# Attention of a graph network on one core: high and low operands in one matmul of 265 columns, with parts of the next aggregation among its tiles

## Chip, cores and metric

The kernel runs on one core of a Trainium2 chip. The metric is the device time of one launch in microseconds (us); lower is better.

## What is computed

Four graph layers are applied to x (4096 x 128) with a dense 0/1 matrix adj (4096 x 4096, float32 in memory). Each layer normalises the rows, applies relu and adds the layer's result to x. The attention is the first layer, a mean aggregation the second.

```python
h = jnp.maximum(_layernorm(x), 0.0)
# layer 0: attention over the neighbours, 4 heads of 32
xp = (h @ W).reshape(n, 4, 32)
e = (s_i[:, None, :] + s_j[None, :, :]) * scale + ((1.0 - adj) * -1e9)[:, :, None]
x = x + einsum('ijh,jhd->ihd', softmax(e, axis=1), xp).reshape(n, 128)
# layer 1: mean aggregation
h = jnp.maximum(_layernorm(x), 0.0)
x = x + h @ W_self + (adj @ h / clip(adj.sum(1), 1)) @ W_neigh
# layer 2: x = x + gru(relu((adj @ h) @ W_msg.T + b_msg), h)
# layer 3: hyperbolic layer, again around adj @ (...)
```

## The kernel before

The nodes are cut into 32 tiles of 128 rows, and four tiles make a group, so there are eight groups. The matrix adj comes in as fp8, one DMA of 512 KB (as fp8) for each tile of rows, issued by GpSimd, and stays in SBUF for all four layers. In the attention the softmax is separable, so each tile of output rows is 32 steps over the source tiles, and a step is two matmuls into the same PSUM bank: 133 columns of high parts (128 values, 4 denominators, a column of ones for the degree), and 132 columns of low parts. Tiles alternate over eight banks, VectorE divides four finished tiles by their denominators, adds them to x and normalises them, and the fp16 high and low parts of the result are the operands `hs_a` of the next layer. That layer aggregates eight column groups, each 64 matmuls of 512 columns (`aggregate(s, first, end)` does the matmuls `first` to `end` of group `s`). After the last attention tile 56 of the 64 matmuls of group 0 run while VectorE finishes the last group, decides whether a general path for unusual data is needed (the flag), and scales and splits the weight matrices (`w16`), for which the layer's first transposes wait.

Of the kernel before, what the change touches and what calls it, by code (L numbers as in the profile page):

```python
# [38 lines left out]
EARLY = 3  # L39
FIRST_TILES = 4  # L40
# [31 lines left out]
def build_graph_stack(nc, x_rows, adj_pieces, proj, consts0, matrices, vectors, p1_rows, out_rows):  # L72
# [8 lines left out]
    with ExitStack() as ctx:  # L81
# [96 lines left out]
        def pair(i, part):  # L178
# [11 lines left out]
        mhalf_wide = mhalf[:, 0:1].to_broadcast([P, NT // 2])  # L190
        top, topall = small[:, 232:241], small[:, 241:250]
        ext, extall = small[:, 211:220], small[:, 220:229]
# [3 lines left out]
        ones_col = small[:, 48:49]  # L196
        odd, wide = small[:, 208:209], small[:, 209:210]
# [26 lines left out]
            "sq0_ready", "var0_ready", "rs0_ready", "pwa_ready", "ext_ready", "extall_ready", "spread_ready", "spreadall_ready", "shift_ready", "w_ready", "whi_ready", "wlo_ready", "y_ready", "hi0_ready", "op0_ready",  # L224
# [10 lines left out]
        x_in = [sem(f"x_in{g}") for g in range(NG)]  # L235
# [100 lines left out]
        def _(dve):  # L336
# [37 lines left out]
            v.memset(log_split, math.log(SPLIT))  # L374
            me.link(v.memset(phalf, 0.5))
            v.memset(small[:, 49:50], 0.0).then_inc(S["consts_set"], 1)

            def centred(g):

                sums = mean[:, g * TG:(g + 1) * TG]  # L380
                rows = x[:, g * TG:(g + 1) * TG, :]
                dve.wait_ge(x_in[g], 16)
# [20 lines left out]
            def variances(half, groups):  # L403

                dve.wait_ge(S["sq0_ready"], groups)
                cols = rs[:, half * NT // 2:(half + 1) * NT // 2]
                v.tensor_scalar(cols, cols, 1.0 / D, EPS_LN, ALU.mult, ALU.add).then_inc(S["var0_ready"], 1)

            for g in range(NG):
# [9 lines left out]
                if g == 5:  # L419
                    variances(0, NG // 2)  # L420
                if g >= 2:
                    projected(g - 2)
            variances(1, NG)
# [38 lines left out]
            dve.wait_ge(S["spreadall_ready"], 1)  # L462
            me.link(v.tensor_tensor(rden[:, 0:4], extall[:, 0:4], extall[:, 4:8], ALU.add))
            me.link(v.tensor_reduce(wide, rden[:, 0:4], AX.X, ALU.max))
            me.link(v.tensor_scalar(wide, wide, WIDE_SPREAD / SCALE, None, ALU.is_gt))

            me.link(v.tensor_scalar(rden[:, 4:5], extall[:, 8:9], (60000.0 / SPLIT) ** 2 / D, None, ALU.is_gt))
            me.link(v.tensor_tensor(wide, wide, rden[:, 4:5], ALU.max))
            dve.wait_ge(S["c0_in"], 16)
            me.step(copy(ident16[:], ident[:]))  # L470


            def attend(g, prev):
# [20 lines left out]
                dve.wait_ge(S["acc_read"], g + 1)  # L494
                me.link(v.tensor_tensor(x[:, group_of(g), :], x[:, group_of(g), :], xn, ALU.add))
                statistics(g)
                high_operand(g, 0, xn)
# [15 lines left out]

            attend(0, None)
            with dve.Fori(1, NG - 1) as g:
                me.loop(g - 1, 4 + 2 * TG + 1 + TG - 1)
                attend(g, g - 1)
            me.end(NG - 2)
            attend(NG - 1, NG - 2)

            def general_attention():
# [84 lines left out]
                dve.wait_ge(turn, TURN_END + 1)  # L606


            me.link(v.tensor_reduce(odd, deg[:], AX.X, ALU.min))
            me.link(v.tensor_scalar(odd, odd, 0.5, None, ALU.is_lt))  # L610
            v.tensor_tensor(odd, odd, wide, ALU.max).then_inc(S["odd_ready"], 1)
            dve.wait_ge(S["odd_sum"], 1)
            v.tensor_scalar(flag, bank[4][0:1, 0:1], 0.5, None, ALU.is_gt).then_inc(S["flag_ready"], 1)
# [9 lines left out]
            me.link(v.tensor_scalar(topall, topall, 1e-30, 1.0 / W_TOP, ALU.max, ALU.mult))  # L623
            me.link(v.reciprocal(w_scale, topall))
            for m in range(NM):
                me.step(v.tensor_scalar(raw[:, m, :], raw[:, m, :], w_scale[:, m:m + 1], None, ALU.mult))
            me.settle()
            me.link(copy(w16[:, 0, :, :], raw[:, 0:NM, :]))
            me.step(v.tensor_tensor(w16[:, 1, :, :], raw[:, 0:NM, :], w16[:, 0, :, :], ALU.subtract))
            me.step(v.tensor_scalar(w_unsplit, topall, 1.0 / SPLIT, None, ALU.mult))  # L630
            me.step(copy(w_unscale, topall))
            me.step(v.tensor_scalar(ih_scale, w_scale[:, M_HR:M_HZ + 1], SPLIT, None, ALU.mult))
            me.step(v.tensor_scalar(b_hn, w_scale[:, M_HN:M_HN + 1], SPLIT, None, ALU.mult))
            me.link(v.reciprocal(deg[:], deg[:]))

            me.step(v.tensor_scalar(deg[:], deg[:], w_unscale[:, M_NEIGH:M_NEIGH + 1], None, ALU.mult))
            me.step(v.tensor_tensor(b_hn, b_hn, b_hh[:, 2:3], ALU.mult))
            me.step(v.tensor_tensor(brz, b_ih[:, 0:2], b_hh[:, 0:2], ALU.add))

            for i in range(2):  # L640
                me.step(v.tensor_scalar(tile(w_ih, i), raw[:, M_IH + i, :], ih_scale[:, i:i + 1], None, ALU.mult))
            me.step(copy(tile(w_ih, 2), raw[:, M_IH + 2, :]))
            for b, y2 in ((b3e, y2e), (b3l, y2l)):
                me.link(v.tensor_tensor_reduce(out=junk, in0=b, in1=b, scale=1.0, scalar=0.0, op0=ALU.mult,
                                               op1=ALU.add, accum_out=y2))
            v.memset(small[:, 51:52], 0.0).then_inc(S["w16_ready"], 1)
# [273 lines left out]
        def _(pool):  # L920
# [9 lines left out]

            for it in range(AHEAD):
                fetch(it)
# [6 lines left out]
            def first_deviations(half):  # L939
                cols = rs[:, half * NT // 2:(half + 1) * NT // 2]  # L940
# [4 lines left out]
            for it in range(AHEAD, AHEAD + 4):  # L945
                fetch(it)
            first_deviations(1)
            pool.wait_ge(S["ext_ready"], 1)
            q.partition_all_reduce(extall[:, 0:4], ext[:, 0:4], P, bass.bass_isa.ReduceOp.max).then_inc(S["extall_ready"], 1)
            for it in range(AHEAD + 4, NT):  # L950
# [3 lines left out]
            with pool.Fori(0, NG - 1) as g:  # L954
                inverse_deviation(g, 0)
            pool.wait_ge(S["top_ready"], 1)
            q.partition_all_reduce(topall, top, P, bass.bass_isa.ReduceOp.max).then_inc(S["topall_ready"], 1)
            inverse_deviation(NG - 1, 0)
# [48 lines left out]
        def _(act):  # L1007
# [65 lines left out]
            with act.If(general > 0):  # L1073
# [5 lines left out]
                act.wait_ge(S["turn"], TURN_END + 1)  # L1079

# [451 lines left out]
```

## Time and profile before

| | |
|---|---|
| time, median of 3 runs | 638.98 us (638.64 to 639.72) |
| profiled execution | 639.87 us |
| its span on the core | 638.1 us |
| TensorE busy | 570.4 us (89%) |
| VectorE busy | 339.5 us (53%) |
| ScalarE busy | 217.9 us (34%) |
| GpSimd busy | 99.9 us (16%) |
| DMA moved | 27.03 MB, of it 16.78 MB adj |

```profile
span 638.1 us, 12600 instructions
PE   2519999999898999999999999899899899999990
DVE  2655233333436433333323766867867755477777
PEclk9978999999999999999999999999999999999995
DMA  8999999999700000000000000000000001101000
GB/s 131 172 135 108 108 108 109 108 108 109 74 4 2 0 1 1 1 0 1 2 1 0 17 2 16 17 1 16 17 1 16 17 18 66 34 35 49 18 34 33
```

The span is cut into 40 slices of 16 us. A digit is the busy share of a slice in tenths, PEclk the granted TensorE clock in tenths of full speed, DMA the busy share of the 16 DMA engines, and GB/s what they moved, counted as written. The attention's matmuls lie in slices 3 to 11.

### The profile page before, as it was taken

Reading aid. Unit: us, or ns where it says so; the run is one execution under the profiler, and the core shown is the slowest. Engines: PE = TensorE matmul, PEld = TensorE weight load, DVE = VectorE, ACT = ScalarE, POOL = GpSimd, SP = SyncE. Lnnn points to the kernel's source line nnn. Section 1 sums busy time; section 2 is a strip of 40 time slices with the busy share of each in tenths; the row PEclk is TensorE's granted clock in tenths of the full one; section 3 lists DMA queues with packets and bytes.
Section 4 is the critical chain, followed back from the end, with each engine's and each line's share of the span. In section 5 each row is a group of like instructions: output and inputs, shape, how many; then the busy total and the mean of one; then the engine's idle time right before and its main releaser. Section 6 shows DMA issues by size and latency. Waiting matters only on the chain.

```text
span 638.1 us, 12600 instructions
## 1 busy us (share of the span) xinstructions
PE 570.4 (89%) x4596; PEld 354.5 (56%) x4596; DVE 339.5 (53%) x1478; ACT 217.9 (34%) x588; POOL 99.9 (16%) x104
## 2 busy tenths in 40 slices
PE   2519999999898999999999999899899899999990
PEld 2419999999844555555444544444444444554540
DVE  2655233333436433333323766867867755477777
ACT  3522000000000111111132676776766773523432
POOL 5345000000000000000001112112111110321311
PEclk9978999999999999999999999999999999999995
DMA  8999999999700000000000000000000001101000
GB/s 131 172 135 108 108 108 109 108 108 109 74 4 2 0 1 1 1 0 1 2 1 0 17 2 16 17 1 16 17 1 16 17 18 66 34 35 49 18 34 33
DMA packets 14084, 27.03 MB, mean 42 GB/s; under 512 B 1104, under 2 KB 1744, under 8 KB 14032
## 3 DMA queue, kind: packets, MB, share of 16 engines
q0 software_dynamic: 8704, 16.78, 26.2%
q1 hardware_dynamic: 5328, 9.51, 4.3%
q8 instruction: 38, 0.62, 0.4%
q14 instruction: 14, 0.11, 0.1%
HBM read 72.43 MB, written 4.19 MB: 120 GB/s over the span
## 4 chain that ended last, share of the span: by engine, by line
PE 59%; DVE 17%; ACT 9%; issue 6%; DMA 4%; POOL 2%; DVEq 1%; SPq 1%; another core or an unknown queue 0%; ACTq 0%
PE acc L1416 33%; PE acc L1233 10%; PE acc L1234 10%; DMA x<-x_rows 4%; ACT w L1058 3%; PE acc L1267 3%; POOL region_st L924 1%; DVE region_st L737 1%; DVE region_st L734 1%; PE acc L1260 1%; ACT region_st L1133 1%; PE acc L1274 1%; PE acc L1352 1%; ACT L1064 1%; DVE region_st L689 1%
## 5 line engine op out<-in xcount | busy, mean ns | idle before, releaser
L1416 PE MATMUL acc<-adj,hs_a 128*128 128x512 fp8e4 x1024 | 229.2, 379 | 0.6 <-DVE hs_a L801 0.3
L1416 PEld LDWEIGHTS acc<-adj,hs_a 128*128 128x128 f16 x1024 | 98.9, 98 | 112.7 <-issue 1.4
L1233 PE MATMUL acc<-region_op,adj 128*128 128x133 f16 x1024 | 126.3, 224 | 14.9 <-issue 11.6
L1234 PE MATMUL acc<-region_op,adj 128*128 128x132 f16 x1024 | 126.3, 223 | 0.0
L1416 PE MATMUL acc<-adj,region_op 128*128 128x512 fp8e4 x512 | 119.6, 379 | 0.0
L1233 PEld LDWEIGHTS acc<-region_op,adj 128*128 128x128 fp8e4 x1024 | 101.2, 99 | 15.7 <-issue 11.8
L1234 PEld LDWEIGHTS acc<-region_op,adj 128*128 128x128 fp8e4 x1024 | 101.1, 99 | 0.0
L1416 PEld LDWEIGHTS acc<-adj,region_op 128*128 128x128 f16 x512 | 49.0, 98 | 54.8 <-issue 4.0
L924 POOL TENSOR_TENSOR region_st<-region_st,small 128x4 f32<-128x4 f32 (+1 forms) x39 | 45.0, 1153 | 213.4 <-ACT w L1058 140.0
L924 POOL TENSOR_TENSOR rs<-rs,small 128x4 f32 (+2 forms) x26 | 30.1, 1159 | 302.2 <-DVE rs L359 262.4
L1040 ACT ACTIVATE hs_a<-rowbuf 128x512 f32 x8 | 5.0, 630 | 124.2 <-DVE rowbuf L365 124.2
L652 DVE SCALAR_TENSOR_TENSOR region_st<-acc,region_st 128x512 f16<-128x512 f16 (+1 forms) x16 | 11.1, 692 | 57.7 <-ACT region_st L1054 53.7
L1047 ACT ACTIVATE hT<-acc 128x1024 f16<-128x1024 f16 x16 | 16.4, 1022 | 51.5 <-PE acc L1260 51.5
L486 DVE TENSOR_SCALAR deg<-acc (+1 forms) x8 | 1.3, 162 | 53.5 <-PE acc L1234 53.1
L1040 ACT ACTIVATE region_op<-region_st 128x512 f32 x8 | 5.0, 630 | 66.8 <-DVE region_st L365 66.8
L1267 PE MATMUL acc<-region_st 128*128 128x128 f16 x288 | 20.0, 220 | 7.3 <-ACT region_st L1115 7.2
L1267 PEld LDWEIGHTS acc<-region_st 128*128 128x128 f16 x288 | 16.9, 98 | 15.9 <-ACT region_st L1115 10.3
L929 POOL DMA_DIRECT2D adj<-adj_pieces x32 | 23.5, 770 | 0.8 <-POOLq L1525 0.8
L365 DVE TENSOR_SCALAR region_st<-x,mean,rs 128x128 f32 (+1 forms) x64 | 17.8, 342 | 10.1 <-POOL rs L924 9.8
L1058 ACT ACTIVATE w<-region_st 128x128 uint8<-128x128 f32 x64 | 19.0, 297 | 11.9 <-DVE region_st L737 11.7
L352 DVE BATCH_NORM_STATS2 small<-x 128x6 f32 (+1 forms) x96 | 20.8, 280 | 1.0
L1190 PE MATMUL acc<-ident,region_op 128*128 128x128 f32 x32 | 6.6, 342 | 15.7 <-DVE region_op L388 12.5
(232 smaller groups left out, 700.5 us busy)
## 6 DMA issues: line engine op xcount, KB each, us to landing
adj<-adj_pieces POOLq DMA_DIRECT2D x32, 512.0 KB, 61.2
x<-x_rows SPq DMA_DIRECT2D x8, 256.0 KB, 16.9
p_rows<-rowbuf SPq DMA_DIRECT2D x8, 256.0 KB, 2.0
region_op<-p_rows SPq DMA_DIRECT2D x8, 256.0 KB, 3.2
out_rows<-x SPq DMA_DIRECT2D x7, 256.0 KB, 2.0
region_st<-matrices SPq DMA_DIRECT2D x1, 768.0 KB, 29.1
out_rows<-x SPq DMA_DIRECT2D x2, 128.0 KB, 1.7
region_op<-proj SPq DMA_DIRECT2D x1, 132.0 KB, 3.0
```

Source lines behind the costliest of these rows:

```text
L352: me.step(v.bn_stats(st[:, t, :], x[:, tile_of(g, t), :].rearrange("p a d -> p (a d)")))
L365: last = v.tensor_scalar(dst(t), x[:, tile_of(g, t), :].rearrange("p a d -> p (a d)"), mean[:, tile_of(g, t)], rs[:, tile_of(g, t)], ALU.s ...
L652: v.scalar_tensor_tensor(aT16[:, 1, :], src, 1.0 / SPLIT, aT16[:, 0, :], ALU.mult, ALU.subtract).then_inc(S["aT_ready"], 1)
L924: return q.tensor_tensor(dst, src, half, ALU.pow)
L929: pool.dma_start(dst, src).then_inc(adj_in[it], 16)
L1040: a.activation(hs[:, group_of(g), 0, :], src, func).then_inc(S["hi_ready"], 1)
L1047: a.activation(hT16, tr16, ACT.Copy).then_inc(S["pre_hT"], 1)
L1058: last = a.activation(tile(junk8, t), src(t), ACT.Square, scale=scale, accum_out=sums[:, t:t + 1])
L1233: mm(bank[it % (2 * TG)][:, 0:HI], adj8[:, it, jt, :], op0[:, jt, 0:HI], start=(jt == 0), stop=False)
L1234: last = mm(bank[it % (2 * TG)][:, 0:LO], adj8[:, it, jt, :], op0[:, jt, HI:OPW], start=False, stop=(jt == NT - 1))
L1267: last = mm(tile(dst, t), srcT[:, part, t * D:(t + 1) * D], w16[:, other, m, :], start=(part + other == 0), stop=(part == 1))
L1416: last = mm(dst, hs[:, jt, part, :], adj8[:, c * TG:(c + 1) * TG, jt, :], start=(k == 0), stop=(k == 2 * NT - 1))
```

## The change

- An attention step is one matmul of 265 columns instead of two; the high part and the low part land side by side in the bank, and VectorE adds them when it empties it. The tiles use four banks (4 to 7), so each group waits until VectorE has read the one before.
- Banks 0 and 1 are thus free for the next layer during the attention. From the third group on, eight matmuls of `aggregate(0, ...)` run before each group's tiles, 48 in all; after the last tile come 8 more, then 44 of group 1, and the general path's flag is read behind those. The transposes and small products of groups 0 and 1 move to later steps.
- The weights are scaled and split between the attention's groups 1 and 2 instead of at its end.
- x comes in five DMAs instead of eight, and GpSimd issues no DMA of adj until the third of them (half of x) has landed. The first layer's deviations are taken in three batches instead of two.
- The maximum of the attention's source scores over the partitions is taken by a transpose, a reduction and a matmul with a diagonal instead of GpSimd's all-reduce.
- In the last layer two steps of the last aggregation move from matmuls 28 and 34 to 8 and 14.

```diff
@@ -37,6 +37,8 @@
 WORK = 3 * PIECE
 AHEAD = 12
 EARLY = 3
+PIECES = ((0, 1), (1, 2), (2, 4), (4, 6), (6, 8))
+BATCHES = ((0, 4), (4, 7), (7, 8))
 FIRST_TILES = 4
 
...
 
         @block.sync
         def _(sp):
-            def fetch_x(g):
-                sp.dma_start(x[:, g * TG:(g + 1) * TG, :], x_rows[:, g * TG:(g + 1) * TG, :]).then_inc(x_in[g], 16)
+            def fetch_x(i):
+                t0, t1 = PIECES[i][0] * TG, PIECES[i][1] * TG
+                sp.dma_start(x[:, t0:t1, :], x_rows[:, t0:t1, :]).then_inc(x_in[i], 16)
 
             fetch_x(0)
+            sp.dma_start(ident[:], consts0).then_inc(S["c0_in"], 16)
             sp.dma_start(pw, proj).then_inc(S["proj_in"], 16)
-            sp.dma_start(ident[:], consts0).then_inc(S["c0_in"], 16)
-            for g in range(1, NG):
-                fetch_x(g)
+            for i in range(1, len(PIECES)):
+                fetch_x(i)
             sp.dma_start(raw.rearrange("p m d -> p (m d)"), matrices).then_inc(S["c1_in"], 16)
             sp.dma_start(vec, vectors).then_inc(S["c2_in"], 16)
...
+            variances(2)
             projected(NG - 1)
             dve.wait_ge(S["xp_read"], NG)
-            dve.wait_ge(S["rs0_ready"], 2)
+            dve.wait_ge(S["rs0_ready"], len(BATCHES))
             rs_b = rs[:].rearrange("p (t a) -> p t a", a=1).to_broadcast([P, NT, HEADS])
             me.link(v.tensor_tensor(w[:], w[:], rs_b, ALU.mult))
             v.tensor_reduce(ext[:, 0:4], w[:].rearrange("p t h -> p h t"), AX.X, ALU.max).then_inc(S["ext_ready"], 1)
             me.link(v.tensor_reduce(ext[:, 4:8], w[:].rearrange("p t h -> p h t"), AX.X, ALU.min))
             v.tensor_scalar(ext[:, 4:8], ext[:, 4:8], -1.0, None, ALU.mult).then_inc(S["spread_ready"], 1)
             me.step(v.memset(op0[:, :, D + HEADS:HI], 1.0))
+            dve.wait_ge(S["extT_full"], 1)
+            me.link(v.tensor_reduce(rden[0:4, 0:1], bank[7][0:4, 0:P], AX.X, ALU.max))
+            v.tensor_scalar(rden[0:4, 4:8], ident[0:4, 0:4], rden[0:4, 0:1], None, ALU.mult).then_inc(S["diag_ready"], 1)
             dve.wait_ge(S["extall_ready"], 1)
-            top_b = extall[:, 0:4].rearrange("p (a h) -> p a h", a=1).to_broadcast([P, NT, HEADS])
+            me.step(copy(extall[:, 0:4], bank[7][:, P:P + 4]))
+            top_b = bank[7][:, P:P + 4].rearrange("p (a h) -> p a h", a=1).to_broadcast([P, NT, HEADS])
...
                     low_operand(prev, 0, xn, hs_a)
-                if last:
-
-                    dve.wait_ge(S["c1_in"], 16)
-                    me.link(v.tensor_scalar(magnitude.bitcast(u32), raw[:, 0:NM, :].bitcast(u32), 0x7FFFFFFF, None, ALU.bitwise_and))
-                    v.tensor_reduce(top, magnitude, AX.X, ALU.max).then_inc(S["top_ready"], 1)
                 dve.wait_ge(S["acc_full"], (g + 1) * TG)
-                sums = acc[:, bass.ds(g % 2 * TG, TG), :] if not isinstance(g, int) else acc[:, g % 2 * TG:(g % 2 + 1) * TG, :]
+                sums = acc[:, TG:2 * TG, :]
                 me.step(v.tensor_scalar(deg[:, group_of(g)].rearrange("p (t a) -> p t a", a=1), sums[:, :, D + HEADS:HI],
                                         1.0, None, ALU.mult))
-                me.link(v.tensor_scalar(rden.rearrange("p (t h) -> p t h", h=HEADS), sums[:, :, D:D + HEADS],
-                                        1e-12, None, ALU.max))
+                rd = rden.rearrange("p (t h) -> p t h", h=HEADS)
+                me.step(copy(rd, sums[:, :, HI + D:OPW]))
+                me.link(copy(xn, sums[:, :, HI:HI + D]))
+                me.step(v.tensor_tensor(rd, rd, sums[:, :, D:D + HEADS], ALU.add))
+                v.tensor_tensor(xn, xn, sums[:, :, 0:D], ALU.add).then_inc(S["acc_read"], 1)
+                me.settle()
+                me.link(v.tensor_scalar(rden, rden, 1e-12, None, ALU.max))
                 me.link(v.reciprocal(rden, rden))
-                num = sums[:, :, 0:D].rearrange("p t (h d) -> p t h d", d=HD)
+                num = xn.rearrange("p t (h d) -> p t h d", d=HD)
                 rb = rden.rearrange("p (t h a) -> p t h a", h=HEADS, a=1).to_broadcast([P, TG, HEADS, HD])
-                v.tensor_tensor(xn.rearrange("p t (h d) -> p t h d", d=HD), num, rb, ALU.mult).then_inc(S["acc_read"], 1)
                 dve.wait_ge(S["acc_read"], g + 1)
...
@@ -511,11 +532,39 @@
                                        ALU.max, ALU.subtract).then_inc(S["hs_ready"], 1)
                 dve.wait_ge(S["hs_ready"], g + count + 1)
 
+            def prepare_weights(me):
+
+                dve.wait_ge(S["c2_in"], 16)
+                dve.wait_ge(S["topall_ready"], 1)
+                me.link(v.tensor_scalar(floor, topall, 1e-30, 1.0 / W_TOP, ALU.max, ALU.mult))
...
             attend(0, None)
-            with dve.Fori(1, NG - 1) as g:
-                me.loop(g - 1, 4 + 2 * TG + 1 + TG - 1)
+            attend(1, 0)
+            spread_is_wide()
+            prepare_weights(me)
+            with dve.Fori(2, NG - 1) as g:
+                me.loop(g - 2, 8 + 2 * TG + 1 + TG - 1)
                 attend(g, g - 1)
-            me.end(NG - 2)
+            me.end(NG - 3)
             attend(NG - 1, NG - 2)
 
...
+                prepare_weights(Steps(dve, S["gen_step"]))
+
...
-
-
-            dve.wait_ge(S["c2_in"], 16)
-            me.step(v.tensor_scalar(deg[:], deg[:], 1.0, None, ALU.max))
-            dve.wait_ge(S["topall_ready"], 1)
...
@@ -928,6 +950,7 @@
                 dst = adj[:].bitcast(fp8)[:, it, :, :].rearrange("p (a j) n -> p a (j n)", a=2)
                 pool.dma_start(dst, src).then_inc(adj_in[it], 16)
 
+            pool.wait_ge(x_in[2], 16)
...
-                pool.wait_ge(S["var0_ready"], half + 1)
-                power(cols, cols, mhalf_wide).then_inc(S["rs0_ready"], 1)
-
-            first_deviations(0)
...
-            for it in range(AHEAD + 4, NT):
+            def first_deviations(i):
...
+                half = mhalf[:, 0:1].to_broadcast([P, (BATCHES[i][1] - BATCHES[i][0]) * TG])
+                power(cols, cols, half).then_inc(S["rs0_ready"], 1)
+
+            for i in range(len(BATCHES)):
+                first_deviations(i)
+            for it in range(AHEAD, NT):
                 fetch(it)
...
             early_projection(NG - 1)
+            pe.wait_ge(S["ext_ready"], 1)
+            nc.tensor.transpose(bank[7][0:4, 0:P], ext[:, 0:4], ident[:]).then_inc(S["extT_full"], 1)
+            pe.wait_ge(S["diag_ready"], 1)
+            mm(bank[7][:, P:P + 4], ones_row, rden[0:4, 4:8], start=True, stop=True).then_inc(S["extall_ready"], 1)
...
@@ -1230,8 +1254,7 @@
             def attend(it, jts):
 
                 for jt in jts:
-                    mm(bank[it % (2 * TG)][:, 0:HI], adj8[:, it, jt, :], op0[:, jt, 0:HI], start=(jt == 0), stop=False)
-                    last = mm(bank[it % (2 * TG)][:, 0:LO], adj8[:, it, jt, :], op0[:, jt, HI:OPW], start=False,
+                    last = mm(bank[TG + it % TG][:, 0:OPW], adj8[:, it, jt, :], op0[:, jt, :], start=(jt == 0),
                               stop=(jt == NT - 1))
                 return last
 
...
-            for it in range(FIRST_TILES, NT):
-                tile_is_in(it)
-                if it % TG == 0 and it >= 2 * TG:
-                    pe.wait_ge(S["acc_read"], it // TG - 1)
-                attend(it, range(NT)).then_inc(S["acc_full"], 1)
-
-
             def split_transposes(src):
...
             FIRST, SECOND, THIRD, FOURTH = range(2 * NG, 2 * NG + 4)
 
-            both_zero = {10: own_transposes, 16: own_self, 24: neighbours}
+            AHEAD_1 = 44
+            both_zero = {45: own_transposes, 50: own_self, 57: neighbours}
+            both_one = {20: own_transposes, 30: own_self, 34: neighbours}
             ball_steps = {FOURTH: {36: (norms, FIRST), 37: (norms, SECOND), 40: (bottom, FIRST), 41: (bottom, SECOND)},
                           FOURTH + 1: {48: (norms, THIRD), 49: (norms, FOURTH), 52: (bottom, THIRD), 53: (bottom, FOURTH)},
                           FOURTH + 3: {12: (norms, FOURTH + 1), 13: (norms, FOURTH + 2),
                                        18: (bottom, FOURTH + 1), 19: (bottom, FOURTH + 2)},
-                          FOURTH + 4: {28: (norms, FOURTH + 3), 34: (bottom, FOURTH + 3)}}
+                          FOURTH + 4: {8: (norms, FOURTH + 3), 14: (bottom, FOURTH + 3)}}
 
             def aggregate(s, first, end):
...
+                    if s == 2 and k in both_one:
+                        both_one[k](1)
+                    if k and s not in (0, 1, 2) and s <= FIRST and k in after[(s - 1) // NG + 1]:
                         after[(s - 1) // NG + 1][k](s - 1)
                     if k in late and NG <= s - 2 < 2 * NG - 1:
                         late[k](s - 2)
                     if k in back and NG <= s - 1 < 2 * NG - 1:
                         back[k](s - 1)
-                    if s and k in own[layer]:
...
+                    if s > 1 and k in own[layer]:
                         own[layer][k](s)
-                    if (c == 0 or s in (SECOND, THIRD, FOURTH)) and jt % TG == 0 and part == 0:
+                    if (c == 0 or s in (1, SECOND, THIRD, FOURTH)) and jt % TG == 0 and part == 0:
                         pe.wait_ge(S["hs_ready"], (layer - 1) * NG + jt // TG + 1)
                     last = mm(dst, hs[:, jt, part, :], adj8[:, c * TG:(c + 1) * TG, jt, :],
                               start=(k == 0), stop=(k == 2 * NT - 1))
@@ -1419,16 +1439,23 @@
                     last.then_inc(S["agg_full"], 1)
 
 
-            pe.wait_ge(S["acc_read"], NG - 1)
-            aggregate(0, 0, 36)
-            pe.wait_ge(S["acc_read"], NG)
+            for it in range(FIRST_TILES, NT):
+                if it % TG == 0:
+                    if it >= 2 * TG:
+                        aggregate(0, 2 * it - 4 * TG, 2 * it - 2 * TG)
+                    pe.wait_ge(S["acc_read"], it // TG)
+                tile_is_in(it)
+                attend(it, range(NT)).then_inc(S["acc_full"], 1)
+            aggregate(0, 48, 56)
+            aggregate(1, 0, 24)
             pe.wait_ge(S["odd_ready"], 1)
-            mm(bank[4][0:1, 0:1], odd, ones_col, start=True, stop=True).then_inc(S["odd_sum"], 1)
-            aggregate(0, 36, 56)
+            mm(bank[3][0:1, 0:1], odd, ones_col, start=True, stop=True).then_inc(S["odd_sum"], 1)
+            aggregate(1, 24, AHEAD_1)
             pe.wait_ge(S["flag_ready"], 1)
             general = pe.value_load(flag, min_val=0, max_val=1)
             with pe.If(general > 0):
 
+                mm(bank[1].rearrange("p (a b) -> p a b", a=TG), hs_a[:, 0, 0, :], adj8[:, 0:TG, 0, :], start=False, stop=True)
                 mm(bank[0].rearrange("p (a b) -> p a b", a=TG), hs_a[:, 0, 0, :], adj8[:, 0:TG, 0, :], start=False, stop=True)
                 turn = S["turn"]
                 pe.wait_ge(turn, 1)
...
+                aggregate(1, 0, AHEAD_1)
             aggregate(0, 56, 2 * NT)
-            for s in range(1, 2 * NG):
+            aggregate(1, AHEAD_1, 2 * NT)
+            for s in range(2, 2 * NG):
                 aggregate(s, 0, 2 * NT)
```

## Rows read from the trace of the kernel before

**Rows 1.** Busy time by stretch: PE, PEld, DVE, ACT, POOL, then PEclk, DMA share, GB/s.

```profile
0.00:8.00 8.00, 0.64 (x3) 0.56 (x3) 2.07 (x12) 2.56 (x9) 6.91 (x14) 1.00 0.72 108
...
80.00:120.00 40.00, 40.00 (x667) 40.00 (x665) 16.17 (x67) 2.06 (x4) 3.04 (x3) 1.00 1.06 108
```

**Rows 2.** PE's waits from 40 to 200 us: total, times, longest.

```profile
PE acc L1233 <- DMA adj<-adj_pieces: 3.3, 4, 0.9
```

**Rows 3.** Chain that ended last, start and duration: the last attention tile, and VectorE's branch.

```profile
172.75 0.76 another core or an unknown queue
173.55 0.23 PE acc L1233
...
187.14 3.72 issue
```

**Rows 4.** Timeline of PE after the last attention tile.

```profile
177.42 7.93 PE L1416 MATMUL acc<-adj,hs_a 128*128 128x512 fp8e4 x36
...
197.65 0.62 PE L1260 MATMUL acc<-ident,hs_a 128*128 128x128 f16 x8 [2.94 <-DVE small L646]
```

More of the change, by code:

```diff
@@ L189, in build_graph_stack @@
         mhalf, phalf = small[:, 4:8], small[:, 8:12]
-        mhalf_wide = mhalf[:, 0:1].to_broadcast([P, NT // 2])
         top, topall = small[:, 232:241], small[:, 241:250]
+        floor = scr[:, 199:208]
         ext, extall = small[:, 211:220], small[:, 220:229]
@@ L196, in build_graph_stack @@
         ones_col = small[:, 48:49]
+        ones_row = hT[0:4, 0:P]
         odd, wide = small[:, 208:209], small[:, 209:210]
@@ L234, in build_graph_stack @@
             "x4_ready", "out_done")}
-        x_in = [sem(f"x_in{g}") for g in range(NG)]
+        x_in = [sem(f"x_in{i}") for i in range(len(PIECES))]
         p1_in3 = [sem(f"p1_in{u}") for u in range(len(UNITS))]
@@ L374, in _ @@
             v.memset(log_split, math.log(SPLIT))
+            v.memset(ones_row, 1.0)
             me.link(v.memset(phalf, 0.5))
@@ L381, in centred @@
                 rows = x[:, g * TG:(g + 1) * TG, :]
-                dve.wait_ge(x_in[g], 16)
+                dve.wait_ge(x_in[[lo <= g < hi for lo, hi in PIECES].index(True)], 16)
                 me.link(v.tensor_reduce(sums, rows, AX.X, ALU.add))
@@ L401, in projected, with variances @@
                 last.then_inc(S["xp_read"], 1)
-            def variances(half, groups):
-                dve.wait_ge(S["sq0_ready"], groups)
-                cols = rs[:, half * NT // 2:(half + 1) * NT // 2]
+            def variances(i):
+                dve.wait_ge(S["sq0_ready"], BATCHES[i][1])
+                cols = rs[:, BATCHES[i][0] * TG:BATCHES[i][1] * TG]
                 v.tensor_scalar(cols, cols, 1.0 / D, EPS_LN, ALU.mult, ALU.add).then_inc(S["var0_ready"], 1)
@@ L419, in _ @@
                 if g == 5:
-                    variances(0, NG // 2)
+                    variances(0)
                 if g >= 2:
                     projected(g - 2)
-            variances(1, NG)
+            variances(1)
             projected(NG - 2)
+            variances(2)
             projected(NG - 1)
             dve.wait_ge(S["xp_read"], NG)
-            dve.wait_ge(S["rs0_ready"], 2)
+            dve.wait_ge(S["rs0_ready"], len(BATCHES))
             rs_b = rs[:].rearrange("p (t a) -> p t a", a=1).to_broadcast([P, NT, HEADS])
@@ L461, in _, with spread_is_wide @@
                 operand_low(g)
[L462 to L468, printed above, removed]
             dve.wait_ge(S["c0_in"], 16)
             me.step(copy(ident16[:], ident[:]))
+            dve.wait_ge(S["c1_in"], 16)
+            me.link(v.tensor_scalar(magnitude.bitcast(u32), raw[:, 0:NM, :].bitcast(u32), 0x7FFFFFFF, None, ALU.bitwise_and))
+            v.tensor_reduce(top, magnitude, AX.X, ALU.max).then_inc(S["top_ready"], 1)
+            def spread_is_wide():
+                dve.wait_ge(S["spreadall_ready"], 1)
+                me.link(v.tensor_tensor(rden[:, 0:4], extall[:, 0:4], extall[:, 4:8], ALU.add))
+                me.link(v.tensor_reduce(wide, rden[:, 0:4], AX.X, ALU.max))
+                me.link(v.tensor_scalar(wide, wide, WIDE_SPREAD / SCALE, None, ALU.is_gt))
+                me.link(v.tensor_scalar(rden[:, 4:5], extall[:, 8:9], (60000.0 / SPLIT) ** 2 / D, None, ALU.is_gt))
+                me.link(v.tensor_tensor(wide, wide, rden[:, 4:5], ALU.max))
             def attend(g, prev):
@@ L494, in attend @@
                 dve.wait_ge(S["acc_read"], g + 1)
+                me.link(v.tensor_tensor(xn.rearrange("p t (h d) -> p t h d", d=HD), num, rb, ALU.mult))
                 me.link(v.tensor_tensor(x[:, group_of(g), :], x[:, group_of(g), :], xn, ALU.add))
                 statistics(g)
+                if last:
+                    dve.wait_ge(S["spreadall_ready"], 1)
+                    me.link(v.tensor_reduce(odd, deg[:], AX.X, ALU.min))
+                    me.link(v.tensor_scalar(odd, odd, 0.5, None, ALU.is_lt))
+                    v.tensor_tensor(odd, odd, wide, ALU.max).then_inc(S["odd_ready"], 1)
@@ L512, in low_operand @@
                 dve.wait_ge(S["hs_ready"], g + count + 1)
-            attend(0, None)
-            with dve.Fori(1, NG - 1) as g:
-                me.loop(g - 1, 4 + 2 * TG + 1 + TG - 1)
+            def prepare_weights(me):
+                dve.wait_ge(S["c2_in"], 16)
+                dve.wait_ge(S["topall_ready"], 1)
+                me.link(v.tensor_scalar(floor, topall, 1e-30, 1.0 / W_TOP, ALU.max, ALU.mult))
+                me.link(v.reciprocal(w_scale, floor))
+                for m in range(NM):
+                    me.step(v.tensor_scalar(raw[:, m, :], raw[:, m, :], w_scale[:, m:m + 1], None, ALU.mult))
+                me.settle()
+                me.link(copy(w16[:, 0, :, :], raw[:, 0:NM, :]))
+                me.step(v.tensor_tensor(w16[:, 1, :, :], raw[:, 0:NM, :], w16[:, 0, :, :], ALU.subtract))
+                me.step(v.tensor_scalar(w_unsplit, floor, 1.0 / SPLIT, None, ALU.mult))
+                me.step(copy(w_unscale, floor))
+                me.step(v.tensor_scalar(ih_scale, w_scale[:, M_HR:M_HZ + 1], SPLIT, None, ALU.mult))
+                me.link(v.tensor_scalar(b_hn, w_scale[:, M_HN:M_HN + 1], SPLIT, None, ALU.mult))
+                me.step(v.tensor_tensor(b_hn, b_hn, b_hh[:, 2:3], ALU.mult))
+                me.step(v.tensor_tensor(brz, b_ih[:, 0:2], b_hh[:, 0:2], ALU.add))
+                for i in range(2):
+                    me.step(v.tensor_scalar(tile(w_ih, i), raw[:, M_IH + i, :], ih_scale[:, i:i + 1], None, ALU.mult))
+                me.step(copy(tile(w_ih, 2), raw[:, M_IH + 2, :]))
+                for b, y2 in ((b3e, y2e), (b3l, y2l)):
+                    me.link(v.tensor_tensor_reduce(out=dve_junk[:, 0:D], in0=b, in1=b, scale=1.0, scalar=0.0, op0=ALU.mult,
+                                                   op1=ALU.add, accum_out=y2))
+                v.memset(small[:, 51:52], 0.0).then_inc(S["w16_ready"], 1)
+            attend(0, None)
+            attend(1, 0)
[3 more added lines that the diff above has]
+                me.loop(g - 2, 8 + 2 * TG + 1 + TG - 1)
                 attend(g, g - 1)
-            me.end(NG - 2)
+            me.end(NG - 3)
             attend(NG - 1, NG - 2)
@@ L606, in general_attention @@
                 dve.wait_ge(turn, TURN_END + 1)
-            me.link(v.tensor_reduce(odd, deg[:], AX.X, ALU.min))
-            me.link(v.tensor_scalar(odd, odd, 0.5, None, ALU.is_lt))
-            v.tensor_tensor(odd, odd, wide, ALU.max).then_inc(S["odd_ready"], 1)
+                prepare_weights(Steps(dve, S["gen_step"]))
             dve.wait_ge(S["odd_sum"], 1)
-            v.tensor_scalar(flag, bank[4][0:1, 0:1], 0.5, None, ALU.is_gt).then_inc(S["flag_ready"], 1)
+            v.tensor_scalar(flag, bank[3][0:1, 0:1], 0.5, None, ALU.is_gt).then_inc(S["flag_ready"], 1)
+            me.link(v.tensor_scalar(deg[:], deg[:], 1.0, None, ALU.max))
+            me.link(v.reciprocal(deg[:], deg[:]))
             dve.wait_ge(S["flag_ready"], 1)
@@ L617, in _ @@
                 general_attention()
-            dve.wait_ge(S["c2_in"], 16)
-            me.step(v.tensor_scalar(deg[:], deg[:], 1.0, None, ALU.max))
-            dve.wait_ge(S["topall_ready"], 1)
[L623 to L634, printed above, removed]
-            me.step(v.tensor_scalar(deg[:], deg[:], w_unscale[:, M_NEIGH:M_NEIGH + 1], None, ALU.mult))
[L637 to L646, printed above, removed]
+            me.step(v.tensor_scalar(deg[:], deg[:], w_unscale[:, M_NEIGH:M_NEIGH + 1], None, ALU.mult))
             def low_aggregate(g, count):
@@ L937, in inverse_deviation @@
                 power(rs[:, group_of(g)], rs[:, group_of(g)], mhalf).then_inc(S["rs_ready"], 1)
-            def first_deviations(half):
-                cols = rs[:, half * NT // 2:(half + 1) * NT // 2]
-                pool.wait_ge(S["var0_ready"], half + 1)
-                power(cols, cols, mhalf_wide).then_inc(S["rs0_ready"], 1)
-            first_deviations(0)
[L945 to L949, printed above, removed]
-            for it in range(AHEAD + 4, NT):
+            def first_deviations(i):
+                cols = rs[:, BATCHES[i][0] * TG:BATCHES[i][1] * TG]
+                pool.wait_ge(S["var0_ready"], i + 1)
+                half = mhalf[:, 0:1].to_broadcast([P, (BATCHES[i][1] - BATCHES[i][0]) * TG])
[3 more added lines that the diff above has]
+            for it in range(AHEAD, NT):
                 fetch(it)
@@ L953, in _ @@
             q.partition_all_reduce(extall[:, 4:9], ext[:, 4:9], P, bass.bass_isa.ReduceOp.max).then_inc(S["spreadall_ready"], 1)
-            with pool.Fori(0, NG - 1) as g:
-                inverse_deviation(g, 0)
             pool.wait_ge(S["top_ready"], 1)
             q.partition_all_reduce(topall, top, P, bass.bass_isa.ReduceOp.max).then_inc(S["topall_ready"], 1)
-            inverse_deviation(NG - 1, 0)
+            with pool.Fori(0, NG) as g:
+                inverse_deviation(g, 0)
             pool.wait_ge(S["flag_ready"], 1)
@@ L1079, in _ @@
                 act.wait_ge(S["turn"], TURN_END + 1)
+                act.wait_ge(S["w16_ready"], 2)
             with act.Fori(0, NG) as g:
@@ L1405, in aggregate @@
                         both_zero[k](0)
-                    if k and s not in (0, 1) and s <= FIRST and k in after[(s - 1) // NG + 1]:
+                    if s == 2 and k in both_one:
+                        both_one[k](1)
+                    if k and s not in (0, 1, 2) and s <= FIRST and k in after[(s - 1) // NG + 1]:
                         after[(s - 1) // NG + 1][k](s - 1)
```

3 lines of the change are left out of this document (2 added, 1 removed).

## The prediction

> While adj streams in, two engines share the bound. The DMA engines are full in mid-attention, at 108 GB/s [rows 1], so a tile of 0.524 MB takes 4.85 us, whereas TensorE needs about 3.85 us for its 64 small matmuls at 0.060 us each (667 in 40 us) [rows 1]. TensorE starts late, catches up with the DMA, and waits for the last four tiles [rows 2]; the last tile starts at 173.55 us, when its data land [rows 3].
>
> One matmul of 265 columns should take about 0.113 us, my estimate from 0.216 us for 512 columns [rows 4], against 0.120 us for the pair. That and the earlier start (no all-reduce, quicker x) therefore buy no more than 0.3 us on the last tile: they become waits for adj. Into those waits fit the 48 matmuls of aggregation, 10.4 us, and VectorE's preparation of the weights; VectorE is busy 16 of 40 us [rows 1]. Holding adj back until half of x is in moves the stream later. The DMA share was 0.72 in the first 8 us [rows 1], so some early idle time existed already; I put the delay at 2.5 us.
>
> The gain lies behind the last tile. Before, TensorE had 56 matmuls done only at 197.65 us, 20.2 us after 177.42, held by VectorE's chain with its branch (3.72 us) and weights [rows 3, 4]. After, that state comes 8 matmuls (1.7 us) behind the last tile, and 44 more matmuls (9.5 us) cover the evacuation and the flag. Less 1 us for TensorE's own branch, this gives 20.2 - 1.7 - 1.0 = 17.5 us. Sum: -17.5 + 2.5 - 0.3 = -15.3 us. The steps moved in the last layer I count as nothing.
>
> Strongest way to slower: the waits for adj, about 1 us in each tile, make the clock fall to half for 14 tiles, whose matmuls then take 7.2 us instead of the DMA's 4.85; that adds 33 us, for 656 us.
>
> I predict 623.7 us, 619.5 to 629.0 in 8 cases of 10; faster by over 0.2% with 0.94, within 0.2% 0.02, slower 0.04.

## Result and profile after

The changed kernel takes 630.83 us (median of 4 runs, 629.30 to 632.52) against 639.07 us before in the same comparison: a ratio of 0.9871, 95% interval 0.9844 to 0.9898. That is faster, by 8.2 us, about half of what was forecast. The profiled spans differ by 9.4 us (638.1 and 628.7).

From the page of the kernel after (TensorE's busy share and granted clock over the span, as shown of before):

```profile
span 628.7 us, 10580 instructions
...
PE   4678899998998899999999999999899899999991
...
PEclk9979999999999999999999999999999999999996
```

Busy time by stretch, the kernel after (columns as in [rows 1]):

```profile
0.00:8.00 8.00, 1.64 (x6) 1.21 (x6) 2.20 (x13) 3.11 (x10) 0.19 (x4) 1.00 0.64 184
...
80.00:120.00 40.00, 39.72 (x329) 31.84 (x327) 19.97 (x81) 1.26 (x2) 2.02 (x2) 1.00 1.06 108
```

TensorE's waits over the whole kernel after (total, times, longest), where [rows 2] had 3.3 us in four waits:

```profile
PE acc L1257 <- DMA adj<-adj_pieces: 4.3, 5, 1.1
...
PE acc L1436 <- DVE hs_a L531: 2.5, 1, 2.5
PE acc L1436 <- issue: 2.1, 1, 2.1
...
PE acc L1283 <- ACT hT L1066: 1.9, 1, 1.9
...
PE acc L1257 <- DVE rowbuf L503: 1.7, 1, 1.7
```

Line 503 is VectorE's last reading of the four banks of a group. One group boundary in the attention, with eight of the moved matmuls in it:

```profile
87.96 1.89 PE L1436 MATMUL acc<-adj,hs_a 128*128 128x512 fp8e4 x8
89.99 14.97 PE L1257 MATMUL acc<-region_op,adj 128*128 128x265 f16 x128
```

The chain that ended last, around the last attention tile, answers to [rows 3]:

```profile
173.01 0.95 another core or an unknown queue
174.00 3.88 PE acc L1257 x32
177.88 6.91 PE acc L1436 x32
...
189.33 2.13 issue
```

The last tile starts at 174.00 us, 0.45 us later than before, again when its part of adj has landed; the stream still runs at 108 GB/s with a DMA share of 1.06. The time went elsewhere. The two timelines of TensorE behind the attention show where. First more of the kernel before, beyond [rows 4]:

```profile
185.87 4.49 PE L1416 MATMUL acc<-adj,hs_a 128*128 128x512 fp8e4 x20
190.65 4.06 PE L1416 MATMUL acc<-adj,hs_a 128*128 128x512 fp8e4 x18 [0.29 <-issue]
...
223.86 0.61 PE L1260 MATMUL acc<-ident,hs_a 128*128 128x128 f16 x8
...
239.65 0.61 PE L1260 MATMUL acc<-ident,hs_a 128*128 128x128 f16 x8
```

Then the kernel after:

```profile
191.46 2.12 PE L1436 MATMUL acc<-adj,hs_a 128*128 128x512 fp8e4 x9 [2.13 <-issue]
...
212.09 0.61 PE L1276 MATMUL acc<-ident,hs_a 128*128 128x128 f16 x8
212.54 2.32 PE L1436 MATMUL acc<-adj,hs_a 128*128 128x512 fp8e4 x10
216.79 0.84 PE L1283 MATMUL acc<-region_st,hT 128*128 128x128 f16 x12 [1.94 <-ACT hT L1066]
217.48 4.44 PE L1436 MATMUL acc<-adj,hs_a 128*128 128x512 fp8e4 x12
...
231.49 0.61 PE L1276 MATMUL acc<-ident,hs_a 128*128 128x128 f16 x8
...
234.76 2.75 PE L1436 MATMUL acc<-adj,hs_a 128*128 128x512 fp8e4 x12
```

The transposes of group 2 are the first point at which both kernels have done the same matmuls: 223.86 us before and 212.09 us after, a lead of 11.8 us. At the transposes of group 3 (239.65 and 231.49) the lead is 8.2 us. In between lie a wait of 1.94 us for ScalarE and 12 matmuls that take 4.44 us, where 12 of the same kind take 2.75 us in the next group. The granted clock tells why; busy time by stretch of the kernel after:

```profile
217.50:222.00 4.50, 4.50 (x20) 1.79 (x18) 0.69 (x1) 0.60 (x1) 0.00 (x0) 0.62 0.00 0
```

At the end the lead is 9.4 us, so 1.2 us were won behind group 3. About 0.4 us of it came before the last layer's final groups: at the same twelve matmuls the kernels are at 594.01 and 585.43 us, a lead of 8.6. The other 0.8 us came in the last layer's end. There VectorE waited before, as its own timeline shows (kernel before, the unit of group 6 and the start of the last one):

```profile
608.97 0.68 DVE L839 SCALAR_TENSOR_TENSOR region_op<-acc,region_op 128x512 f16<-128x512 f32 x1
611.42 0.16 DVE L342 TENSOR_SCALAR region_st<-acc 128x4 f32<-128x4 f32 x1 [1.77 <-PE acc L1352]
...
623.28 0.68 DVE L839 SCALAR_TENSOR_TENSOR region_op<-acc,region_op 128x512 f16<-128x512 f32 x1
```

After, that wait of 1.77 us is gone, and a shorter one, for ScalarE, stands ahead of VectorE's last unit (VectorE's timeline of the kernel after):

```profile
613.91 0.69 DVE L861 SCALAR_TENSOR_TENSOR region_op<-acc,region_op 128x512 f16<-128x512 f32 x1 [1.00 <-ACT region_op L1181]
```

1.77 - 1.00 is the 0.8 us.

### The profile page after: what moved, and what is told of

It is laid out like the page before. It is cut to its first block, busy times and chain, and to the rows that moved or that the text cites. A ratio compares the mean times of both kernels' runs of the same rounds, so it can differ in the third digit from the quotient of the medians.

```text
span 628.7 us, 10580 instructions
## 1 busy us (share of the span) xinstructions
PE 569.0 (90%) x3575; PEld 330.3 (53%) x3575; DVE 350.1 (56%) x1515; ACT 217.7 (35%) x588; POOL 100.2 (16%) x104
## 3 DMA queue, kind: packets, MB, share of 16 engines
HBM read 72.43 MB, written 4.19 MB: 122 GB/s over the span
## 4 chain that ended last, share of the span: by engine, by line
PE 58%; DVE 19%; ACT 11%; issue 7%; POOL 2%; DMA 1%; DVEq 1%; another core or an unknown queue 1%; SPq 0%; ACTq 0%; POOLq 0%
PE acc L1436 33%; PE acc L1257 17%; ACT w L1077 4%; PE acc L1283 3%; POOL region_st L946 2%; DVE region_st L759 1%; DVE region_st L756 1%; ACT region_st L1153 1%; DMA x<-x_rows 1%; ACT L1083 1%; PE acc L1290 1%; DVE region_st L369 1%; PE acc L1276 1%; POOL rs L946 1%; ACT L1088 1%
## 5 line engine op out<-in xcount | busy, mean ns | idle before, releaser
L1436 PE MATMUL acc<-adj,hs_a 128*128 128x512 fp8e4 x1024 | 231.9, 381 | 4.9 <-DVE hs_a L531 2.5
L1257 PE MATMUL acc<-region_op,adj 128*128 128x265 f16 x1024 | 123.3, 281 | 10.5 <-DMA adj<-adj_pieces 4.3
L1257 PEld LDWEIGHTS acc<-region_op,adj 128*128 128x128 fp8e4 x1024 | 100.3, 99 | 34.3 <-DMA adj<-adj_pieces 6.4
L946 POOL TENSOR_TENSOR rs<-rs,small 128x4 f32 (+3 forms) x27 | 30.9, 1145 | 289.3 <-DVE rs L363 270.4
L497 DVE TENSOR_SCALAR deg<-acc 128x4 f32 (+1 forms) x8 | 1.3, 162 | 50.6 <-PE acc L1257 50.6
L1077 ACT ACTIVATE w<-region_st 128x128 uint8<-128x128 f32 x64 | 19.0, 297 | 11.9 <-DVE region_st L759 11.7
L1290 PE MATMUL acc<-hT,region_st 128*128 128x512 f16 x72 | 16.9, 380 | 3.9 <-ACT hT L1066 3.9
L369 DVE TENSOR_SCALAR rowbuf<-x,mean,rs 128x128 f32 (+1 forms) x32 | 8.9, 341 | 20.4 <-POOL rs L946 20.4
L700 DVE TENSOR_SCALAR region_st<-region_st 128x8 f32<-128x8 f32 (+1 forms) x9 | 1.5, 172 | 32.6 <-POOL region_st L946 32.6
```

The costliest lines, as they stand in the source:

```text
L369: last = v.tensor_scalar(dst(t), x[:, tile_of(g, t), :].rearrange("p a d -> p (a d)"), mean[:, tile_of(g, t)], rs[:, tile_of(g, t)], ALU.s ...
L946: return q.tensor_tensor(dst, src, half, ALU.pow)
L1077: last = a.activation(tile(junk8, t), src(t), ACT.Square, scale=scale, accum_out=sums[:, t:t + 1])
L1257: last = mm(bank[TG + it % TG][:, 0:OPW], adj8[:, it, jt, :], op0[:, jt, :], start=(jt == 0), stop=(jt == NT - 1))
L1290: last = mm(dst, w16[:, other, m, :], srcT[:, part, :], start=(part + other == 0), stop=(stop and other == 1))
L1436: last = mm(dst, hs[:, jt, part, :], adj8[:, c * TG:(c + 1) * TG, jt, :], start=(k == 0), stop=(k == 2 * NT - 1))
```

## Experiments

Theory A: adj's stream sets the attention's end, and the gain is the matmuls that the change runs in the attention's spare time, less a new wait in group 2 of the next layer. Rival B: TensorE bounds the attention, and its single matmul and earlier start make the gain.

### The step as two matmuls again

```diff
-                    last = mm(bank[TG + it % TG][:, 0:OPW], adj8[:, it, jt, :], op0[:, jt, :], start=(jt == 0),
+                    mm(bank[TG + it % TG][:, 0:HI], adj8[:, it, jt, :], op0[:, jt, 0:HI], start=(jt == 0), stop=False)
+                    last = mm(bank[TG + it % TG][:, HI:OPW], adj8[:, it, jt, :], op0[:, jt, HI:OPW], start=False,
```

> The changed kernel with each attention step cut again into two matmuls (133 and 132 columns into the same layout of the bank); all else stays. Theory A (the attention waits for adj, and the step of 265 columns takes 0.121 us, as long as the pair of before at 0.0603 us each): the last tile starts at 174.0 us as now, its 32 steps take 3.86 instead of 3.87 us, the time stays at 630.8 us within 1 us. Rival B (TensorE's matmuls bound the attention, and the gain of the change comes from the single matmul and the earlier start): the time rises by more than 2 us.

Measured: 630.93 us (4 runs, ratio to before 0.9846, interval 0.9815 to 0.9877), against 630.83 (ratio 0.9871) with the single matmul in the comparison of the result. The chain of this kernel, and its busy time in a stretch at the attention's end:

```profile
177.85 6.91 PE acc L1438 x32
```

```profile
170.00:172.00 2.00, 2.00 (x36) 2.00 (x34) 0.00 (x0) 0.00 (x0) 0.00 (x0) 1.00 0.20 19
```

The attention ends at 177.85 us, as after the change, and the times can't be told apart. One figure of the expectation was misread, though. A tile's 3.87 us for 32 steps includes the drain of its last matmul (0.28 us); without it a step is (3.87 - 0.28) / 31 = 0.116 us, against 0.120 us for the pair. Over 1024 steps that is 4 to 5 us of TensorE, and with the pair the waits for adj, 4.3 us after the change, are gone from the list of waits. The stream was nearly through by then: the DMA share from 170 to 172 us is 0.20, against 0.71 after the change. So in this execution TensorE itself set the attention's end, and that the end is the same to 0.03 us is chance. In four of the other kernels, all with the single matmul, adj was in earlier than after the change and the last tile started at 171.9 to 173.3 us, where the pair started it at about 173.8. There the single matmul may be worth up to 2 us, an estimate from these rows. The medians show no such gain.

### The low parts left out

```diff
-                    last = mm(bank[TG + it % TG][:, 0:OPW], adj8[:, it, jt, :], op0[:, jt, :], start=(jt == 0),
+                    last = mm(bank[TG + it % TG][:, 0:HI], adj8[:, it, jt, :], op0[:, jt, 0:HI], start=(jt == 0),
                               stop=(jt == NT - 1))
+                    if jt == 0:
+                        mm(bank[TG + it % TG][:, HI:OPW], adj8[:, it, jt, :], op0[:, jt, HI:OPW], start=False, stop=False)
```

> The changed kernel without the low-part columns (132 of 265) of the attention in all steps but the first of each tile, so that the attention's matmul work is halved and the low parts of 31 of 32 source tiles are left out of the sum. Theory A (adj's stream bounds the attention): the last tile starts at 174.0 us as now, only its own matmuls are shorter by 1.9 us: 629 us, and no lower than 626. Rival B (TensorE bound): the attention's end moves forward by tens of us, toward 590 us or less.

Measured: 628.85 us in one run. TensorE's waits and the start of the last tile in this kernel:

```profile
PE acc L1257 <- DMA adj<-adj_pieces: 35.2, 17, 3.9
PE acc L1438 <- DVE hs_a L531: 11.9, 2, 8.1
```

```profile
174.32 0.23 PE L1257 MATMUL acc<-region_op,adj 128*128 128x133 f16 x1 [2.77 <-DMA adj<-adj_pieces]
...
174.45 2.80 PE L1257 MATMUL acc<-region_op,adj 128*128 128x133 f16 x31
```

Half of the attention's matmul work is gone, and the last tile starts at 174.32 us, not earlier. The work saved turned into waits, 35.2 us for adj and 11.9 for the operand `hs_a`, and into a slower clock: the granted clock from 80 to 120 us was 0.91, and the 31 matmuls of the last tile, behind a wait of 2.77 us, took 2.80 us where those of the tile before took 1.99. Rival B falls: the end of the changed kernel's attention is the stream's.

### The 48 matmuls taken out of the attention

```diff
-                    if it >= 2 * TG:
-                        aggregate(0, 2 * it - 4 * TG, 2 * it - 2 * TG)
...
-            aggregate(0, 48, 56)
+            aggregate(0, 0, 56)
```

> The changed kernel with the 48 matmuls of the next layer's group 0 taken out of the attention; they run right behind the last attention tile, ahead of the 8 of before. Theory A: the last tile still starts at 174.0 us, since its data land then, and everything behind comes 48 x 0.216 = 10.4 us later: 641.2 us, slower than the kernel before the change by about 2 us. Rival B (TensorE bound in the attention): the last tile starts up to 10 us earlier and what was moved comes back behind it; the time stays within 2 us of 630.8.

Measured: 636.66 us (7 runs, ratio 0.9949, interval 0.9932 to 0.9966), 5.7 us slower than with the pair on the same chip (630.93). The changed kernel itself wasn't run in this comparison; by its ratio to before, 0.9871, the loss is 5.0 us. The direction is A's, and B's "within 2 us" fails, but the size is half of the 10.4 us, and A's "slower than before" was missed: this kernel is still 3.0 us faster than the one before (639.70). TensorE's waits and its timeline in this kernel:

```profile
PE acc L1257 <- DVE rowbuf L503: 15.0, 7, 3.9
...
PE acc L1257 <- DMA adj<-adj_pieces: 3.3, 4, 1.0
```

```profile
90.45 14.97 PE L1257 MATMUL acc<-region_op,adj 128*128 128x265 f16 x128 [1.86 <-DVE rowbuf L503]
...
172.94 3.87 PE L1257 MATMUL acc<-region_op,adj 128*128 128x265 f16 x32 [1.02 <-DMA adj<-adj_pieces]
176.65 17.43 PE L1436 MATMUL acc<-adj,hs_a 128*128 128x512 fp8e4 x80
...
199.16 2.12 PE L1436 MATMUL acc<-adj,hs_a 128*128 128x512 fp8e4 x9 [0.53 <-issue]
...
224.49 0.84 PE L1283 MATMUL acc<-region_st,hT 128*128 128x128 f16 x12 [1.94 <-ACT hT L1066]
225.17 2.75 PE L1436 MATMUL acc<-adj,hs_a 128*128 128x512 fp8e4 x12
```

The first rows show where the 48 matmuls had run. Without them TensorE waits 15.0 us, in seven waits, until VectorE has read the four banks; with them it was 1.7 us, and the waits for adj are much the same (3.3 and 4.3). The eight matmuls ahead of a group fill the time in which VectorE empties the banks, a wait that the change brings with it.

Behind the attention the 48 matmuls cost what was expected: 80 of them now take 17.43 us, where 32 took 7.07. Three other things were smaller in this execution: adj's last part was in 1.06 us earlier (172.94 against 174.00), TensorE stood 0.53 instead of 2.13 us at its branch, and the clock did not fall behind the 1.94 us wait (2.75 instead of 4.44 us). 10.4 - 1.1 - 1.6 - 1.7 = 6.0 us, against 6.3 us between the spans (635.0 and 628.7). Why the branch is cheaper here isn't known.

### Two steps of the second layer moved

```diff
+            both_two = {6: own_self, 14: neighbours}
...
+                    if s == 3 and k in both_two:
+                        both_two[k](2)
-                    if k and s not in (0, 1, 2) and s <= FIRST and k in after[(s - 1) // NG + 1]:
+                    if k and s not in (0, 1, 2, 3) and s <= FIRST and k in after[(s - 1) // NG + 1]:
...
-                    if s > 1 and k in own[layer]:
+                    if s > 1 and k in own[layer] and (s, k) != (2, 60):
```

> The changed kernel with two steps of the second layer moved: the self product of group 2 from matmul 60 of aggregation group 2 to matmul 6 of group 3, and the neighbour product of group 2 from matmul 8 to 14 of group 3. Theory A: the wait of 1.94 us for ScalarE's transposed rows and the 1.7 us by which the 12 matmuls behind it were slow (4.28 instead of 2.59 us, at a lower granted clock) both vanish, -3.6 us: 627.2 us. Rival C (the chain of VectorE, GpSimd and ScalarE from group 1 to group 3 is as long as the matmuls beside it, so the wait only moves to group 3): within 1 us of 630.8 us.

Measured: 626.48 us (4 runs, ratio 0.9777, interval 0.9752 to 0.9801), 4.4 us faster than the pair's kernel on the same chip, whose wait was in place. Timeline of this kernel:

```profile
212.38 0.61 PE L1276 MATMUL acc<-ident,hs_a 128*128 128x128 f16 x8
212.83 4.48 PE L1439 MATMUL acc<-adj,hs_a 128*128 128x512 fp8e4 x20
217.15 0.83 PE L1283 MATMUL acc<-region_st,hT 128*128 128x128 f16 x12
...
227.99 0.61 PE L1276 MATMUL acc<-ident,hs_a 128*128 128x128 f16 x8
```

The wait is gone, and TensorE doesn't wait in group 3 in its place; 20 matmuls take 4.48 us, as 20 at full clock do. From the transposes of group 2 to those of group 3 it takes 15.61 us, where the kernel after took 19.40: 3.8 us less. Rival C falls. Part of the 4.4 us isn't the wait's: in this execution the attention also ended 1.6 us earlier than after the change (176.28 and 177.88), and 9 matmuls behind the branch took 3.18 instead of 2.12 us.

### adj issued from the start

```diff
-            pool.wait_ge(x_in[2], 16)
```

> The changed kernel without GpSimd's wait for half of x, so that adj's DMAs are issued from the start again, beside those of x; x still comes in five pieces. Theory A (the room for the 48 moved matmuls comes from the attention's early start, 34.8 us instead of 47.7, and that from x landing ahead of adj): x lands 10 to 20 us later, the attention starts at 42 to 45 us, about 8 us later; TensorE has 6.8 us of waits in the attention of the changed kernel (4.3 for adj, 2.5 for the operand of the first moved matmuls) to take that up, so its end comes 1 to 3 us later and the time is 632 to 634 us. Rival D (the hold-back only delays the stream, which alone sets the attention's end): adj's last tile lands earlier by 0.5 to 2 us, the time is 629 to 630.5 us.

Measured: 629.53 us (4 runs, ratio 0.9848, interval 0.9821 to 0.9875), which can't be told from the changed kernel's 0.9871 and is far from 632 to 634. Timeline of TensorE in this kernel:

```profile
37.80 16.39 PE L1256 MATMUL acc<-region_op,adj 128*128 128x265 f16 x128 [3.63 <-issue]
...
171.88 3.87 PE L1256 MATMUL acc<-region_op,adj 128*128 128x265 f16 x32 [0.99 <-DMA adj<-adj_pieces]
```

My theory fell here. The attention starts 3.0 us later (37.80 against 34.84), not 8, and the stream ends 2.1 us earlier (171.88 against 174.00), so the rival stands: with x in five DMAs, holding adj back buys nothing that this comparison resolves. The 2.1 us can't all be put down to this edit, since the kernels that do hold adj back started their last tile anywhere from 172.40 to 174.32 us.

What theory A said of the early start wasn't tested by this, as the start moved by only 3 us. Of the 8.5 us that TensorE waited in the attention of the changed kernel (4.3 for adj, 2.5 for `hs_a`, 1.7 for the banks) 5.0 were left here, so the later start was taken up by waits. A start as late as before, 47.71 us, is 12.9 us later and more than 8.5; by these rows the attention would then end about 4 us later, an estimate that no run checks.

### Operand rows 268 values apart

```diff
+STRIDE = 268
...
-        op0 = region_op[:].rearrange("p (t c) -> p t c", c=OPW)
+        op0 = region_op[:].rearrange("p (t c) -> p t c", c=STRIDE)
```

> The changed kernel with the attention's operand rows 268 fp16 values apart instead of 265, so that each of the 265-column reads begins at a multiple of 8 bytes; the computation is the same. If the step's 0.121 us (0.113 us was my estimate) comes from odd starting addresses, the 32 steps of a tile take 3.6 us instead of 3.87; if not, they stay at 3.87 us. The attention's end moves by 0.3 us at most, as adj bounds it, so the time stays within 1.5 us of 630.8 either way.

Measured: 628.41 us in one run. A tile takes 3.83 instead of 3.87 us, and a step without the drain (3.83 - 0.28) / 31 = 0.1145 us instead of 0.1158. Odd addresses explain at most 0.0013 us of a step. The last tile started at 173.31 us, when its part of adj had landed, so none of this reaches the kernel's time.

## Why the prediction was right in direction and wrong in size

**What makes the changed kernel faster.** The main cause is that 48 matmuls of the next layer, 10.4 us, run during the attention, where TensorE has time to spare, and no longer behind it. The attention's end is set by the stream of adj: with half of its matmul work taken away the last tile still started at 174.3 us, against 174.0. TensorE now starts the attention at 34.8 instead of 47.7 us and has that much more time until the stream ends. With the 48 matmuls put behind the attention again the kernel took 636.7 us, against 630.9 for a kernel of the same comparison that keeps them inside (and has two matmuls in each step). That is 5.7 us and not 10.4, as three small effects were milder in that kernel's execution.

A smaller part is that TensorE stands 2.1 instead of 3.6 us behind the last tile, as it no longer waits for the weights; this is read from the traces and wasn't tried alone. At the transposes of the second layer's group 2, the first point at which both kernels have done the same matmuls, the lead is 11.8 us; 3.6 us of it are lost in group 2 of the second layer, and 1.2 us won behind it: 9.4 us between the spans, 8.2 between the medians.

**That the 48 matmuls fit into waits for adj: they fit, but into another wait.** The change cuts the attention from eight banks to four, and TensorE then has to wait at each group until VectorE has read them. Without the 48 matmuls these waits came to 15.0 us, with them to 1.7, while the waits for adj hardly differed (3.3 and 4.3 us). The time is free all the same, because the stream ends the attention. The prediction had no term for the emptying of the banks.

**That adj's stream bounds the attention: right. That the single matmul and the earlier start are worth at most 0.3 us on the last tile: not contradicted, in part by luck.** With two matmuls in each step the time was 630.93 instead of 630.83 us. But in that kernel TensorE no longer waited for adj and was itself the last, so the single matmul keeps a margin that an early stream can turn into time. The earlier start is what makes the room for the 48 matmuls; no run takes it away. The estimate of 0.113 us for a step was close: 0.116 us. The Trainium skill, TensorE: Matmul & The Clock Gate, section "Back-to-back issue gap", gives for a matmul taken by itself a duration by the number of columns that would be 0.1129 us here, an estimate from that page; the measurement is 3% above it. For a stream of matmuls with their weight loads, which is what runs here, the same section gives 131 ns at 512 columns; the trace has 216 ns, so there the measurement decides.

**That holding adj back until half of x is in costs 2.5 us: too high.** The last tile started only 0.45 us later (DMA share in the first 8 us 0.64, before 0.72). With adj issued from the start it was in 2.1 us earlier than after the change, but this moved by as much between kernels that hold it back, and the time was 629.5 us, within the noise of 630.8.

**That 17.5 us lie behind the last tile: the step that failed.** The prediction took TensorE to have only 56 matmuls done at 197.65 us, where the first transposes begin, and set the whole of those 20.2 us against the 1.7 us of the 8 matmuls that remain. TensorE's timeline of the kernel before holds 36, 20 and 18 matmuls in that stretch, 74 in all: the kernel before had finished group 0 and run 10 matmuls of group 1 before it stopped for the weights. The 18 that were missed are 18 x 0.216 = 3.9 us that the change could not win. TensorE's own branch around the general path took 2.1 us, where I had allowed 1.0. That makes 17.5 - 3.9 - 1.1 = 12.5 us. Measured, the stretch from the last tile to the transposes of group 2 shrank from 46.4 us (177.42 to 223.86) to 34.4 (177.72 to 212.09), by 12.1 us and not 17.5.

**That the moved steps of the next layer cost nothing was taken for granted: the second failure.** The sum has no term for them. In group 2 the neighbour product of group 1 now comes at matmul 34 instead of 8, while the self product of group 2 stays at 60. Between the two VectorE, GpSimd and ScalarE work one after another (add, statistics, power, normalise, relu, copy), and TensorE waited 1.94 us for them. Behind the wait the granted clock was 0.62 on average over 4.5 us, part of the time at 1.2 instead of 2.4 GHz, and 12 matmuls took 4.44 instead of 2.75 us. With the self product of group 2 moved into group 3, and its neighbour product to a later step there, the kernel took 626.5 us, 4.4 us below a kernel of the same comparison that had the wait. The profiled executions show 3.8 us of this in the group itself, and a lead of 1.3 us ahead of it that has other causes.

**The way to a slower kernel, the clock falling during the waits for adj: did not occur.** The granted clock was 1.00 from 80 to 120 us, with waits for adj of at most 1.1 us, and only five of them in place of one in each tile. The clock does fall behind longer ones: with the matmul work halved, and waits of up to 3.9 us, it was 0.91 there. The last tile started at the same time even so.

**The sum by what was measured:** -12.1 (behind the last tile) + 0.3 (attention's end, 177.42 to 177.72) + 3.6 (group 2) - 1.2 (behind it) = -9.4 us, the difference of the spans. The prediction had -17.5, +2.5 - 0.3, 0 and 0 for these. Of the 1.2 us, 0.8 were won in the last layer, where VectorE's wait of 1.77 us for the norms is gone and one of 1.00 us for ScalarE is left; 0.4 came in the third layer, where TensorE's waits for ScalarE were 1.3 us before and 0.9 after. That the steps moved in the last layer made the 0.8 us was read from the traces and not tried alone.

## To carry to other kernels

Where a stream of data bounds a stage, count the matmuls that run behind it in the old kernel row by row before pricing what moving them can win; only idle time and work that moves into time that the stream leaves free is won. Where the change also takes buffers away, look for the waits that this brings: here they, and not the waits for data, took the moved work. A step taken from one place of a tight schedule shortens the way to its next user: check each chain through the other engines for the distance that is left, and price a short wait at its own length plus the slow clock that may follow it.

## What the runs showed of the hardware

A wait of TensorE of about 2 us was followed by a lower clock in some executions and not in others. Behind the same 1.94 us wait the next 12 matmuls took 4.28 us by the chain after the change and with two matmuls in each step, and 2.59 us in the four other kernels that have the wait. Behind the branch around the general path the clock fell in three kernels, after 2.12, 2.56 and 2.62 us of idle, and not in two others, after 2.13 and 2.25 us. The stretch behind it in the kernel with two matmuls in each step:

```profile
191.40:195.00 3.60, 3.58 (x14) 1.61 (x15) 0.24 (x1) 0.00 (x0) 0.00 (x0) 0.61 0.02 7
```

This may be part of the wider spread, 629.3 to 632.5 us after against 638.6 to 639.7 before; that wasn't tried.

adj is stored as float32 and lands as fp8, a quarter of the bytes: 108 GB/s written are 432 GB/s read, and 72.43 MB were read in the whole kernel, of which adj is 67.1. The Trainium skill, DMA: Bandwidth & Descriptors, section "Where 436 GB/s comes from", gives 435 GB/s as the ceiling of the ports; the trace agrees, if the bytes before the cast are those that count. The same section says that for transfers between HBM (the chip's memory) and SBUF the HBM side binds, at about 358 GB/s; here, with one core at work, 432 GB/s were read.

The time at which the last part of adj was in varied from 171.9 to 174.3 us over the executions, by more than the order of the DMAs explains; no run here shows why. Behind the branch TensorE stood between 0.53 and 2.62 us in the changed kernel and its variants.
